# The first expert layer of a two-layer block: from dense experts to slot tiles in float32

### Which function is being tuned?

```python
x = hidden_states.reshape(-1, hdim)                      # 1024 x 256
probs = jax.nn.softmax(x @ gate_w.T, axis=-1)            # 8 experts
routing_weights, selected = jax.lax.top_k(probs, 2)
routing_weights = routing_weights / (routing_weights.sum(axis=-1, keepdims=True) + 1e-20)
combine = jnp.sum(jax.nn.one_hot(selected, 8) * routing_weights[..., None], axis=1)
out = jax.nn.silu(x @ shared_gate.T) * (x @ shared_up.T) @ shared_down.T      # width 352
g = jnp.einsum('nh,eih->nei', x, expert_gate)                                # width 176 each
u = jnp.einsum('nh,eih->nei', x, expert_up)
y = jnp.einsum('nei,ehi->neh', jax.nn.silu(g) * u, expert_down)
out = out + jnp.einsum('neh,ne->nh', y, combine)
```

### Which lines change?

`moe` is replaced by `moe0_sparse`. The routed part uses the slot scheme of the second expert layer: 8 experts, 2 choices per token, tiles of 128 slots, 8 + 15 = 23 tiles (one for each expert, 15 more that go to whichever expert has more than 128 tokens). Rows are gathered from DRAM, all products are single float32 ones, and each scored row is put, without adding, at its own place in DRAM for choice one or choice two. The shared expert stays dense: six units (3 blocks x 2 halves) of gate and up in float32; five run ahead of the slot tiles, the sixth and all of its down products behind them. At the end both parts and the shared result are added to the residual. All expert weights are loaded at the start of the stage; the shared ones in the stage before. The constants of the slot scheme are made once, in `moe0_sparse`, and kept for the last stage. In attention and the last stage one buffer each now lies in the shared expert's weight room.

```diff
-def moe(nc, G, loads):
+def moe0_sparse(nc, G, loads, C):
             @block.gpsimd
             def _(pool):
+                C.pool(pool)
...
+                def gather(j):
+                    if j >= 6:
+                        pool.wait_ge(s_t, j - 5)
+                        pool.wait_ge(s_y, j - 5)
+                    pool.indirect_dma_start(xg[:, j % 6, :], None, rows,
+                                            bass.IndirectOffsetOnAxis(ap=get_row[:, j:j + 1], axis=0)
+                                            ).then_inc(s_xg[j % 6], 16)
+
+                def scatter(j):
+                    pool.wait_ge(s_y, j + 1)
+                    pool.indirect_dma_start(parts_dram, bass.IndirectOffsetOnAxis(ap=put_row[:, j:j + 1], axis=0),
+                                            y[:, j % 4, :], None).then_inc(s_put[j % 4], 16)
...
+                for j in range(6):
+                    gather(j)
+                pool.wait_ge(s_row, 2)
+                for j in range(L0_TILES):
+                    scatter(j)
+                    if j + 6 < L0_TILES:
+                        gather(j + 6)
...
             @block.tensor
             def _(pe):
                 ln.tensor(pe)
...
-                gate_up(0, 0, 0, False)
-                gate_up(0, 0, 1, False)
...
-                turn(0, 0, True)
-                with pe.Fori(1, BLOCKS // 2, 1) as i:
-                    turn(2 * i - 1, 1, False)
-                    turn(2 * i, 0, False)
...
+                shared_gate_up(0)
+                shared_gate_up(1)
...
+                shared_gate_up(2)
+                shared_gate_up(3)
+                for c in range(TILES * TOP):
+                    pe.wait_ge(s_hot, c // TOP + 1)
+                    m = pe.matmul(bank[7][:, 0:L0_TILES], at_lane[:, c, :], at_tile[:, c, :], start=c == 0,
+                                  stop=c == TILES * TOP - 1)
+                m.then_inc(s_slots, 1)
+                shared_gate_up(4)
...
+                def gate_up(j):
...
+                    for k in range(KT):
+                        m = pe.matmul(out, xgt[:, j % 3, k, :], w_gu[:, :, k, bass.ds(L0_FEATURES * e, L0_FEATURES)],
+                                      start=k == 0, stop=k == KT - 1)
+                    m.then_inc(s_gu, 1)
...
+                def down(j):
...
+                    for b in range(2):
+                        m = pe.matmul(bank[6 + j % 2][:, 0:DIM], hid_t[:, j % 2, b, :],
+                                      w_d[:, bass.ds(e, 1), b, :].squeeze(1), start=b == 0, stop=b == 1)
+                    m.then_inc(s_d, 1)
+
+                pe.wait_ge(s_owner, 1)
+                turn(0)
+                turn(1)
+                for j in range(L0_TILES + 2):
+                    if j >= 2:
+                        turn_hidden(j - 2)
+                    if j < L0_TILES:
+                        gate_up(j)
+                    if j >= 2:
+                        down(j - 2)
+                    if j + 2 < L0_TILES:
+                        turn(j + 2)
+                pe.wait_ge(s_hid, L0_TILES)
+                shared_gate_up(EARLY_UNITS)
...
+                for i in range(TILES):
...
+                    for b in range(SHARED_BLOCKS):
+                        m = pe.matmul(shared_bank(i // 2)[:, DIM * (i % 2):DIM * (i % 2) + DIM],
+                                      sh_hid[:, b, P * i:P * i + P], shared_d[:, b, :], start=b == 0,
+                                      stop=b == SHARED_BLOCKS - 1, skip_group_check=True)
...
-def moe_sparse(nc, G, loads):
+def moe_sparse(nc, G, loads, C):
...
-                pool.iota(lane_i[:], [[0, 1]], 0, 1).then_inc(s_iota, 1)
-                pool.iota(col_i[:], [[1, P]], 0, 0).then_inc(s_iota, 1)
...
-                dve.wait_ge(s_iota, 6)
-                dve.tensor_copy(lane[:], lane_i[:]).then_inc(s_const, 1)
...
```

More of the change, by code:

```diff
@@ L862, in __init__ @@
         else:
[L863 to L873, removed]
+            self.shared_gu = kit.sb("shared_gate_up", [P, SHARED_BLOCKS, 2, KT, P])
+            self.shared_d = kit.sb("shared_down", [P, SHARED_BLOCKS, DIM])
+            self.s_shared = kit.sem("shared_expert_loaded")
     def start(self, sp):
@@ L936, in moe @@
[L936 to L944, removed]
@@ L974, in moe @@
[L974 to L1004, removed]
+        w_gu = kit.sb("moe0_gate_up", [P, 2, KT, L0_OWN])
@@ new lines, in moe0_sparse @@
+        w_d = kit.sb("moe0_down", [L0_HALF, E, 2, DIM])
+        xt = kit.sb("moe0_xt", [P, KT, TOKENS])
+        logits = kit.sb("moe0_logits", [P, TILES, E])
+        peak = kit.sb("moe0_peak", [P, TILES])
+        weight = kit.sb("moe0_weight", [P, TILES, E])
+        best = kit.sb("moe0_best_eight", [P, TILES, 8])
+        above = kit.sb("moe0_above_bar", [P, TILES, E])
+        taken = kit.sb("moe0_taken", [P, TILES, E], F16)
+        count = kit.sb("moe0_above_count", [P, TILES])
+        equal = kit.sb("moe0_at_bar", [P, 1, TILES, 2 * E])
@@ new lines, in moe0_sparse @@
+        sums = kit.sb("moe0_at_bar_sums", [P, 2, TILES, 2 * E])
+        total = kit.sb("moe0_total", [P, TILES])
+        more_at = kit.sb("moe0_more_tiles_compared", [P, E, 7])
+        more = kit.sb("moe0_more_tiles", [P, E + 1])
+        starts = kit.sb("moe0_more_tiles_before", [P, E])
+        ends = kit.sb("moe0_more_tiles_up_to", [P, E])
+        base = kit.sb("moe0_later_key_base", [P, E])
+        lift = kit.sb("moe0_first_key_lift", [P, E])
+        lifted = kit.sb("moe0_first_keys", [P, TILES, E])
@@ new lines, in moe0_sparse @@
+        picked = kit.sb("moe0_slot_score_picked", [P, 2, E])
+        score = kit.sb("moe0_slot_score", [P, 4])
+        y = kit.sb("moe0_slot_out", [P, 4, DIM])
+        last = [w_gu[:].rearrange("p g k f -> p (g k f)")[:, 0:TILES * DIM].rearrange("p (u d) -> p u d", d=DIM), xn[:]]
+        ln = TurnedNorm(kit, "moe0_norm", G)
+        norm = Norm(kit, "attention_norm", G)
+        s_w = [kit.sem(f"moe0_expert{e}_loaded") for e in range(E)]
+        s_logits = kit.sem("moe0_logits_done")
+        s_route = kit.sem("moe0_routing_step")
@@ new lines, in moe0_sparse, with put_done, load_parts @@
+        s_y = kit.sem("moe0_slot_out_done")
+        s_last = [[kit.sem(f"moe0_parts{p}_part{j}_loaded") for j in range(4)] for p in range(2)]
+        s_x = kit.sem("moe0_part_added")
+        s_res = kit.sem("moe0_residual_added")
+        def put_done(j):
+            return 16 * (j // 4 + 1)
+        def load_parts(eng, p):
+            for j in range(L0_TILES - 4, L0_TILES):
+                eng.wait_ge(s_put[j % 4], put_done(j))
+            for j in range(4):
+                eng.dma_start(last[p][:, 2 * j:2 * j + 2, :],
+                              by_tile(parts_dram[TOKENS * p + 2 * P * j:TOKENS * p + 2 * P * j + 2 * P, :])
+                              ).then_inc(s_last[p][j], 16)
@@ L1006, in moe, with last_block, loaded, unit @@
+        def last_block(e):
+            return ((e + 1) * L0_FEATURES - 1) // P
+        def loaded(e):
+            return 16 * (last_block(e) - (last_block(e - 1) if e else -1) + 1)
+        def unit(u):
+            return u % SHARED_BLOCKS, u // SHARED_BLOCKS
+        def shared_bank(j):
+            return bank[(4, 5, 0, 1)[j]]
         with nc.Block() as block:
@@ L1008, in _ @@
             def _(sp):
[L1009 to L1031, removed]
+                sp.dma_start(by_tile(rows[0:TOKENS, 0:DIM]), xn[:]).then_inc(s_rows_x, 16)
+                for e in range(E):
+                    for b in range(last_block(e - 1) + 1 if e else 0, last_block(e) + 1):
+                        sp.dma_start(w_gu[:, :, :, P * b:P * b + P],
+                                     G["moe0_gate_up"][P * b:P * b + P, :].rearrange("p (g k f) -> p g k f", g=2, k=KT)
+                                     ).then_inc(s_w[e], 16)
+                    sp.dma_start(w_d[:, e, :, :],
+                                 G["moe0_down"][L0_FEATURES * e:L0_FEATURES * (e + 1), :].rearrange(
+                                     "(b p) c -> p b c", p=L0_HALF)).then_inc(s_w[e], 16)
+                    if e == 0:
+                        sp.wait_ge(s_zeros, 1)
+                        sp.dma_start(rows[TOKENS:ROWS_KEPT, :], zeros[:]).then_inc(s_rows_0, 16)
@@ L1041, in stage @@
-                def stage(b, par, first, last):
-                    for h in range(HALVES):
-                        u = 2 * b + h
-                        later = not (first and par == 0)
-                        pool.wait_ge(s_acted, u + 1)
-                        if later:
-                            pool.wait_ge(s_h_lo, u - 1)
-                        row = scores[:, bass.ds(b, 1), HALF * h:HALF * h + HALF].squeeze(1)
-                        pool.tensor_tensor(hid[:, h, :], act_out[:, h, :], row, ALU.mult).then_inc(s_hid, 1)
@@ L1051, in _ @@
-                block_stages(pool, stage, (lambda: pool.wait_ge(s_spread[1], 16 * part_sizes[1]),
```

(178 more changed lines are left out.)

509 lines of the change are left out of this document (298 added, 211 removed).

### What does the profiler show before the change?

How to read it: one execution, slowest core, us unless ns; L and a number is a source line. 1 busy time by engine, 2 the same in 40 slices (tenths; PEclk the granted TensorE clock), 3 DMA queues, 4 the chain that set the end, 5 groups by cost and what they waited for, 6 DMA issues and landing times. The chain is left out here.

```text
span 665.3 us, 9544 instructions
## 1 busy us (share of the span) xinstructions
PE 550.9 (83%) x2877; PEld 321.4 (48%) x2877; DVE 402.3 (60%) x932; ACT 274.1 (41%) x596; POOL 326.5 (49%) x296
## 2 busy tenths in 40 slices
PE   2998798888659799998297899866599999999980
PEld 1443244434423344443253777656456665666640
DVE  5794887976433344444658899864854445555541
ACT  3678121211223334433289688801244444444430
POOL 3000987631202333333565699922037888777751
PEclk9999899999887899999599899985569999999996
DMA  7000100000049211130000787004034555455537
GB/s 247 1 0 2 47 0 1 0 0 1 1 120 257 84 47 47 47 106 33 0 1 0 238 279 251 2 1 150 5 114 75 82 87 86 73 82 84 81 50 213
DMA packets 37179, 49.86 MB, mean 75 GB/s; under 512 B 6808, under 2 KB 27432, under 8 KB 37136
## 3 DMA queue, kind: packets, MB, share of 16 engines
q1 hardware_dynamic: 24944, 34.46, 16.8%
q0 software_dynamic: 9024, 12.71, 11.9%
q10 hardware_dynamic: 3168, 2.16, 1.0%
HBM read 38.46 MB, written 10.85 MB: 74 GB/s over the span
## 5 line engine op out<-in xcount | busy, mean ns | idle before, releaser
L1504 POOL DMA_INDIRECT moe_sums_dram<-slot_out,slot_row x47 | 76.5, 1627 | 33.8 <-ACT slot_out L1573 31.4
L1837 PE MATMUL banks<-moe_gate_up,slot_x_turned 128*128 (+1 forms) x188 | 90.5, 604 | 0.0
L1049 POOL TENSOR_TENSOR moe_hidden<-moe_activated,moe_scores_spread 128x512 f32<-128x512 f32 x28 | 35.9, 1284 | 97.0 <-DVE moe_activated L1201 64.4
L1496 POOL DMA_INDIRECT slot_x<-moe_rows_dram,slot_row x47 | 47.1, 1001 | 40.0 <-DVE slot_row L1703 26.0
L1732 DVE TENSOR_SCALAR slot_gate<-banks 128x256 f32<-128x256 f32 x47 | 20.0, 425 | 74.6 <-PE banks L1837 74.6
L590 PE MATMUL banks<-scaled_x,g_masked 128*128 128x512 f32 x112 | 58.0, 626 | 6.9 <-DVE banks L715 6.8
L2248 POOL TENSOR_TENSOR w_qkv_raw<-probs,probs_hi 128x768 f16<-128x768 f32 x32 | 52.5, 1648 | 8.8 <-ACT probs_hi L2265 8.5
L1555 ACT ACTIVATE slot_sigmoid<-slot_gate 128x256 f32<-128x256 f32 x47 | 19.6, 417 | 88.7 <-DVE slot_gate L1732 88.7
L1183 DVE TENSOR_TENSOR moe_hidden_lo<-moe_hidden,moe_hidden_hi 128x512 f16<-128x512 f32 x28 | 19.4, 692 | 60.5 <-ACT moe_hidden_hi L1075 60.5
L715 DVE TENSOR_TENSOR banks<-banks,target_factors 128x512 f32<-128x512 f32 x60 | 41.5, 692 | 18.9 <-PE banks L590 18.8
L200 PE MATMUL banks<-moe_xt_hi,moe_gate_up_hi 128*128 128x512 f16 x112 | 44.6, 398 | 8.0 <-DVE moe_activated L1201 8.0
(11 more groups left out here) (303 smaller groups left out, 1349.6 us busy)
## 6 DMA issues: line engine op xcount, KB each, us to landing
moe_gate_up<-moe_gate_up_dram SPq DMA_DIRECT2D x16, 512.0 KB, 3.9
moe_down<-moe_down_dram SPq DMA_DIRECT2D x16, 256.0 KB, 5.1
moe_raw_gate_up<-moe_gate_up_dram SPq DMA_DIRECT2D x14, 256.0 KB, 2.8
moe_scores_spread<-moe_scores_dram SPq DMA_DIRECT2D x4, 512.0 KB, 9.7
moe_raw_down<-moe_down_dram SPq DMA_DIRECT2D x14, 128.0 KB, 2.1
w_in_raw<-w_in_dram SPq DMA_DIRECT2D x2, 672.0 KB, 6.6
moe_sums_dram<-zero_rows SPq DMA_DIRECT2D x1, 1152.0 KB, 5.1
residual<-x_dram SPq DMA_DIRECT2D x4, 256.0 KB, 3.7
```

The costliest lines, as they stand in the source:

```text
L1049: pool.tensor_tensor(hid[:, h, :], act_out[:, h, :], row, ALU.mult).then_inc(s_hid, 1)
L1496: pool.indirect_dma_start(xg[:, j % 6, :], None, rows, bass.IndirectOffsetOnAxis(ap=slot_row[:, j:j + 1], axis=0)).then_inc(s_xg[j % 6], 16)
L1504: pool.indirect_dma_start(sums_dram[j % 2], bass.IndirectOffsetOnAxis(ap=slot_row[:, j:j + 1], axis=0), y[:, j % 4, :], None, compute_op=A ...
L1837: m = pe.matmul(out.rearrange("p (c f) -> p c f", f=P), xgt[:, j % 3, k, :], w_gu[:, bass.ds(4 * e, 4), k, :], start=False, stop=k == KT - 1)
```

### How fast was the old version?

| | before |
|---|---|
| median of three runs | 667.0 us (663.35 to 667.59) |
| the profiled execution | 667.13 us, span 665.3 us |
| TensorE (PE) busy | 550.9 us, 83% |
| VectorE (DVE) busy | 402.3 us, 60% |
| GpSimd (POOL) busy | 326.5 us, 49% |
| ScalarE (ACT) busy | 274.1 us, 41% |
| 220 to 309 us, inside `moe`: PE / DVE / ACT / POOL busy | 87.84 / 39.62 / 33.84 / 29.50 us, granted clock 0.98 |
| 500 to 560 us, slot tiles of `moe_sparse`: the same | 59.65 / 30.09 / 25.95 / 48.47 us, granted clock 1.00 |

### What was expected?

It took TensorE as the bound before and GpSimd after, at 3.2 us a tile; the stage ending 12 us earlier, near 312 us, and 2 us saved in the last layer gave 653 us, range 638 to 673 us.

### Faster or slower?

Change in run time: -3.3%.

The kernel after takes 643.62 us (median of four runs, 642.93 to 645.0); the kernel before takes 667.3 us (four runs, 663.35 to 667.66). The ratio is 0.9666, with a 95% interval of 0.9642 to 0.9689: 3.3% faster, 23.7 us.

A forecast was written before the change was run, and what follows sets the result against it.

The forecast's parts named there:

- the bound before: First expert layer before the change: TensorE bounds its middle, busy in 87.84 of the 89.00 us between 220 and 309 us.
- the time to the first tile: First expert layer: about 10 us from normalized rows to logits, then 25 us; first of 23 tiles starts near 210 us.
- a tile on TensorE: New slot loop: gate and up 1.2 us; with down product and four transposes a tile costs TensorE 2.5 us.
- GpSimd issues a gather in 1.00 us and a scatter in 1.59 us, 3.2 us a tile, 23 tiles take 66 us: New slot loop: GpSimd's cost of a tile, with 0.3 us before each gather and scatter, and of all 23 tiles.
- the 312 us forecast: First expert layer: joining, statistics and normalizing add 12 us, so the stage ends near 312 us, 12 us earlier.
- GpSimd becomes the bound: New slot loop: GpSimd at 3.2 us a tile sets the pace, TensorE needing 2.5 us.
- the head and the tail: Around the slot loop: about 10 us before the first scatter; 10 us of last gather, tile and landing; then loading and joining.
- TensorE's 14 us for the shared expert: End of the stage: last shared unit and 24 down products take TensorE 14 us, done when the part sums are loaded back.
- The rival: Slot loop: lower TensorE clock, a tile 5 us instead of 3.2 us, 694 us; slower by over 1% had chance 0.17.
- Constants made early: Last layer: constants made before it save 2 us more on its chain.

### Why the prediction held, and where its sum was off

**The outcome and its cause.** The kernel became 23.7 us faster, 667.3 to 643.6 us, where 653 us was forecast. The stage is the first expert layer, from the first normalizing ahead of it to the last one behind it; it became 24.5 us shorter, from two causes. TensorE has 20.4 us less to do in the stage (108.6 us of float16 products, three for each one that is wanted, over all tokens, against 88.2 us of float32 products for chosen slots and the shared expert): with the gate and up products of the slot tiles made twice, 27 us of work, the stage took 22.8 us more and was as long as before within 2 us (the kernel took 19.2 us more, as the last layer's router products happened to run at the higher clock). And the DMAs that wrote each token's score over the partitions, 5.6 MB, are gone: with them alone left out of the kernel before, 11.6 us went. Together these two exceed the gain. The stage gave 24.5 us; the spreading alone gives 11.8 us of that, so the move to slots itself brought 12.7 us net for 20.4 us less work, and 7.7 us went into waits that the dense loop without the spreading did not have: TensorE has almost nothing to do from 197.6 to 202.6 us while VectorE builds the one-hots of the slot plan, 5.4 us are lost in the tile loop (from the third tile's gate and up products to the last one's 20 intervals in 55.2 us, 2.76 us each, where 2.49 is free of waits), and TensorE is not full while the last tiles drain (it waits 1.4 us there). How the 7.7 us divide among these was not tested. Another 3.3 us went between this stage and attention. The stage ended 13.5 us earlier than forecast, the way from there to the last layer became 4.2 us longer, which was not forecast, and the kernel ended 9.4 us below the forecast: two misses of opposite sign, of which one took a part of the other.

**Foreseen: the bound before.** The prediction took TensorE as the bound before, and that holds: TensorE is busy in 89.31 of the 92.90 us from 220 to 312.9 us. But it looked at the loop in its steady state alone. It did not see that the 38 us ahead of it held waits and a lower clock that belong to the spreading of the scores: TensorE waited 3.0 and 3.5 us for it and ran at a granted clock of 0.50 behind each wait, 11.6 us in all by the run without it. This did not spoil its sum, since it built the new stage from its parts and compared it with the whole old one, but it left out one of the two causes.

**Foreseen: the time to the first tile.** It said near 210 us, 10 us from normalized rows to logits and, as in the last layer, 25 us from there to the first tile. Measured: 8.5 us and 26.0 us, turned at 207.8 us, gate and up from 209.3 us.

**Foreseen: a tile on TensorE.** 2.5 us of products and transposes, from the last layer's prices; measured 2.49 us.

**Mis-sized: "GpSimd issues a gather in 1.00 us and a scatter in 1.59 us, 3.2 us a tile, 23 tiles take 66 us".** The 1.59 us is the price of a scatter that adds. The new one only puts and takes 0.99 us, so the pair is 2.57 us and the scatters stretch over 59.8 us. This is 6.2 us of the 13.5 us by which the stage ended earlier than the 312 us forecast (298.5 us). When a memset ahead of each scatter put GpSimd back to 3.09 us a tile, the scatters took 65.5 us as forecast, and the stage was 4.8 us longer. The conclusion "GpSimd becomes the bound" also fell short: it stands level with TensorE. With half of the contraction of each slot tile left out the tiles still came only every 2.57 us and the kernel gained 8.0 us of 23.

**Mis-sized: the head and the tail.** The forecast had 10 us from the first tile to the first scatter; measured 8.1 us (207.8 to 215.9), and with the earlier first tile the first scatter came 4 us earlier. It had 26 us from the last scatter's turn to the end of the stage; measured 22.9 us (275.6 to 298.5). The sum for this part is also 2 us off in itself: 210, 10, 66 and 10 us give 296 us and not 294 us. And its order is another than forecast. The forecast let the landing and the loading back of the part sums end last and took TensorE's 14 us for the shared expert as hidden behind them. But TensorE starts these at 273.7 us and ends at 287.7 us, VectorE's last addition of the shared result waits for that, and the loads of the part sums, issued from 277.2 to 279.0 us and landing at most 7.3 us later, were in by 286.3 us. So the end of the stage goes by TensorE's shared products and the 10.9 us behind them.

**The rival.** With a fifth of its time idle in the slot loop TensorE was to get the lower clock, for 694 us. It did not come: the granted clock was 1.00 from 209.3 to 272 us, with TensorE busy in 58.95 of 62.70 us. The slower pace would not have brought it either. With GpSimd slowed so that tiles came every 3.09 us, the pace of the forecast, it was 1.00 from 211 to 276 us, busy in 58.87 of 65.00 us. With half of the contraction left out TensorE was busy in 43.77 of 56.40 us, over a fifth idle, and the mean clock was still 0.94: it fell to 0.50 twice, for about 3 us each, behind gathers that TensorE had waited 1.9 and 1.8 us for. So what the rival had wrong is that the lower clock would hold for the whole loop.

**Smaller.** Constants made early were to save 2 us in the last layer; from its last normalizing to its logits it is 12.34 us before (449.58 to 461.92) and 11.66 us after (428.31 to 439.97), 0.7 us. TensorE's router products lie on that way and take 6.98 us before and 6.85 us after. The 3.3 us that attention now starts later after the stage were not foreseen; semaphores to clear account for 0.6 us, shown by a run with 22 more of them, and 2.7 us are unexplained.

### What carries over to other kernels?

Price a stage by its first microseconds as well as by its loop: look for the largest transfer there and at what was issued behind it, for a block that lands in 16.5 us instead of 2.8 us is a wait that no share of busy time shows. When work is cut by choosing rows, count what the rows cost the engine that moves them, with the price of the very form of transfer (a put is not an add), and set it beside TensorE's cost of a tile; with level engines the next cut on one of them brings a part of its size (here 8.0 us of 23). A mechanism that replaces another removes its side costs too: ask what a run without the old side cost would take. And a single run of a kernel can gain or lose some us in a stage that was not touched (here 2.8 us by the clock of 32 products), so set the length of the changed stage beside the time of the kernel.

### What did the runs show of the hardware?

- GpSimd is busy 0.99 us with an indirect put of 128 rows of 1 KB and 1.59 to 1.64 us with the same that adds; a gather takes 0.97 to 1.00 us. Each is preceded by 0.3 us of issue.
- Behind 5.6 MB of spreading on the same queue a 256 KB weight load landed 16.5 us after its issue, with a median of 2.8 us elsewhere. TensorE ran at the lower of its clock levels (0.50) for the 5.7 us after its 3.0 us wait for that traffic, and at 1.00 in the same stretch with the spreading left out.
- In the slot tiles TensorE's granted clock stayed at 1.00 with 58.87 of 65.00 us busy and tiles every 3.09 us. With 43.77 of 56.40 us busy it fell to 0.50 twice, for about 3 us, each time after waits of 1.8 to 1.9 us for a gather.
- 32 float32 router products of 16 columns took 6.85 us at a granted clock of 0.50 and 4.03 us in another run at 0.88.
- Five or six semaphore clears more on an engine cost 0.6 us, about 0.1 us each.
